# Lead-in of a vision-tower kernel: the first patches and weights loaded in halves, the large constants issued later

## The edit

The load of tile 0's patches and the load of the base row with the patch weights are each cut into two column halves and issued in the order patches, weights, patches, weights; each pair counts on a semaphore of its own, and the first three of tile 0's six products wait for the first pair, the last three for the second. The first weight half carries the base row (192 columns) and three of the six weight blocks. ScalarE issues the second part of the constants only once the first pair has landed. TensorE's zero products go from 19 to 13. The product for the embedding base goes to bank 6 and stands behind tile 0's patch products; TensorE no longer waits for VectorE to have read it.

```diff
--- before.py
+++ after.py
@@ -304,7 +304,8 @@
         late_in = [sem(f"late_in{n}") for n in range(LATE)]
         x_zeros = sem("x_zeros")
         bias_in = sem("bias_in")
-        patch_w_in, attn_w_in, rest_w_in = sem("patch_w_in"), sem("attn_w_in"), sem("rest_w_in")
+        begin_in = [sem("begin_in0"), sem("begin_in1")]
+        attn_w_in, rest_w_in = sem("attn_w_in"), sem("rest_w_in")
         x_in = [sem(f"x_in{n}") for n in range(4)]
         pads_a = sem("pads_a")
         pads_set, fill_set = sem("pads_set"), sem("fill_set")
@@ -438,8 +439,13 @@
                 a, b = _F[name][0], sum(_F[last])
                 sp.dma_start(front[:, a:b], fw[:, a:b]).then_inc(done, 16)
 
-            load_x(0)
-            load_front("bcls", "wpatch", patch_w_in)
+            a, b = _F["bcls"][0], sum(_F["wpatch"])
+            for n in range(2):
+                cols = slice(n * PK * 64, (n + 1) * PK * 64)
+                sp.dma_start(patches(0)[:, cols], xp[0][:, cols]).then_inc(begin_in[n], 16)
+                half = b - PK * D // 2
+                cols = slice(half, b) if n else slice(a, half)
+                sp.dma_start(front[:, cols], fw[:, cols]).then_inc(begin_in[n], 16)
             load_x(1)
             load_x(2)
             load_x(3)
@@ -664,6 +670,7 @@
         def _(act):
 
             act.dma_start(ct[:, 0:NFIRST], cst[:, 0:NFIRST]).then_inc(first_in, 16)
+            act.wait_ge(begin_in[0], 32)
             act.dma_start(ct[:, NFIRST:], cst[:, NFIRST:]).then_inc(consts_in, 16)
 
             act.wait_ge(first_in, 16)
@@ -936,7 +943,7 @@
             dve.wait_ge(first_in, 16)
 
             dve.wait_ge(base_done, 1)
-            dve.tensor_tensor(base[:, :], ps[0][:, 0:D], const("pos"), ALU.add).then_inc(base_ready, 1)
+            dve.tensor_tensor(base[:, :], ps[6][:, 0:D], const("pos"), ALU.add).then_inc(base_ready, 1)
             dve.wait_ge(base_ready, 1)
 
             def embed(g):
@@ -1292,8 +1299,11 @@
                 if g >= 2:
 
                     pe.wait_ge(q_ready, g * 2)
-                pe.wait_ge(x_in[n % 4], (n // 4 + 1) * 16)
+                if n:
+                    pe.wait_ge(x_in[n % 4], n // 4 * 16 + (16 if n % 4 else 0))
                 for k in range(PK):
+                    if n == 0 and k % (PK // 2) == 0:
+                        pe.wait_ge(begin_in[k // (PK // 2)], 32)
                     last = mm(bank[:, D * t:D * t + D], patches(n)[:, 128 * k:128 * k + 128], wpatch[:, k, :],
                               start=(k == 0), stop=(k == PK - 1))
                 last.then_inc(patch_done, 1)
@@ -1302,6 +1312,9 @@
                 if g < 2:
                     for t in range(GT):
                         patch(g, t)
+                        if g == 0 and t == 0:
+                            pe.wait_ge(first_in, 16)
+                            mm(ps[6][:, 0:D], const("who", 2), bcls, start=True, stop=True).then_inc(base_done, 1)
 
             def a2(g):
                 w = A[g]
@@ -1502,12 +1515,8 @@
                 last.then_inc(lg_done, 1)
 
             pe.wait_ge(fill_set, 1)
-            for _ in range(19):
+            for _ in range(13):
                 mm(ps[7][:, 0:96], zeros[:, 0:128], zeros[:, 0:96], start=True, stop=True)
-            pe.wait_ge(first_in, 16)
-            pe.wait_ge(patch_w_in, 16)
-            mm(ps[0][:, 0:D], const("who", 2), bcls, start=True, stop=True).then_inc(base_done, 1)
-            pe.wait_ge(base_ready, 1)
             def ranks(q):
 
                 pe.wait_ge(ohs_ready, q + 1)
```

## The program it belongs to

```python
def tok(x, W, b):                                   # 32 images, 3 x 84 x 84, patches of 16 x 16
    y = conv(x, W, window_strides=(16, 16), padding='VALID') + b      # 25 patches an image, 192 wide
    return y.reshape(Bn, L, Hp * Wp).transpose(0, 2, 1) + pos

h = tok(x, W, b)
h = concatenate([cls_tok, h], axis=1)               # 26 tokens an image
h = h + attn(layernorm(h))                          # 12 heads of 16, causal
h = h + ffn(layernorm(h))                           # rms norm, grouped attention with rope, 16 experts, top 2
```

## The kernel as it stood

| | |
|---|---|
| time, median of 3 runs | 280.55 us (279.51 to 281.08) |
| profiled execution | 281.31 us, span 279.5 us |
| TensorE matmul busy | 245.4 us, 88% of the span |
| VectorE, ScalarE, GpSimd busy | 141.0 us, 91.9 us, 98.6 us |
| mean granted TensorE clock | 0.976 of full speed |
| DMA over the span | 29.63 MB, mean 106 GB/s |

### Its profile

One profiled execution on the slowest core, in us unless ns is written; L12 is line 12 of the kernel. 1 busy time (PEld: TensorE's weight loads), 2 busy tenths in 40 slices (PEclk: granted clock), 3 DMA queues, 4 the chain that ended last, 5 costly groups with the idle time before them and its releaser, 6 DMA issues.

```text
span 279.5 us, 5713 instructions
## 1 busy us (share of the span) xinstructions
PE 245.4 (88%) x2283; PEld 219.5 (79%) x2283; DVE 141.0 (50%) x376; ACT 91.9 (33%) x253; POOL 98.6 (35%) x102
## 2 busy tenths in 40 slices
PE   8988988899798999698999979987999999999910
PEld 8886877788697878687999979877899899996610
DVE  0166935767834766644746775364464333331205
ACT  0928742314523016412612212203333233333400
POOL 4035001296021395021347022217567455522220
PEclk9999999999999999999999979999999999999975
DMA  7603895005001005001000000354999211210036
GB/s 273 276 2 113 331 416 219 0 0 227 2 0 25 0 15 212 2 0 26 0 0 4 0 2 2 76 155 117 370 370 356 88 47 54 59 42 27 18 106 205
DMA packets 11169, 29.63 MB, mean 106 GB/s; under 512 B 1700, under 2 KB 5908, under 8 KB 10884
## 3 DMA queue, kind: packets, MB, share of 16 engines
q1 hardware_dynamic: 8116, 23.74, 23.3%
q0 software_dynamic: 1872, 3.84, 4.7%
q10 hardware_dynamic: 1152, 1.64, 1.7%
HBM read 25.33 MB, written 3.88 MB: 105 GB/s over the span
## 4 chain that ended last, share of the span: by engine, by line
PE 51%; DVE 16%; POOL 14%; issue 11%; ACT 4%; DMA 3%; POOLq 0%; DVEq 0%; ACTq 0%
PE banks L1486 6%; PE banks L1419 5%; PE banks L1615 5%; PE banks L1297 4%; POOL experts L573 4%; POOL parts L634 4%; PE banks L1436 3%; PE banks L1639 3%; PE banks L1609 3%; PE banks L1506 3%; POOL rstd_a L528 2%; DVE experts L908 2%; POOL front L628 2%; PE banks L1345 2%; POOL experts L578 2%
## 5 line engine op out<-in xcount | busy, mean ns | idle before, releaser
L634 POOL DMA_INDIRECT parts<-front,entry_rows x19 | 20.2, 1064 | 31.4 <-DVE front L1235 31.1
L1419 PE MATMUL banks<-experts,front 96*96 96x208 f32 x160 | 29.3, 339 | 1.3 <-DVE experts L1015 1.3
L1419 PEld LDWEIGHTS banks<-experts,front 96*96 96x96 f32 x160 | 25.9, 163 | 4.0 <-DVE experts L1015 2.0
L573 POOL TENSOR_TENSOR experts<-experts 96x416 f32<-96x416 f32 x20 | 23.6, 1187 | 13.3 <-DVE experts L1015 13.3
L1015 DVE TENSOR_TENSOR experts<-banks,constants 96x416 f32<-96x416 f32 x40 | 21.4, 581 | 11.3 <-PE banks L1419 5.9
L528 POOL TENSOR_TENSOR rstd_a<-variance_a,constants 128x2 f32<-128x2 f32 (+1 forms) x8 | 6.9, 860 | 55.5 <-DVE variance_a L901 36.3
L1615 PE MATMUL banks<-probs_by_key,experts 128*128 128x128 f32 x192 | 25.7, 284 | 0.0
L1615 PEld LDWEIGHTS banks<-probs_by_key,experts 128*128 128x128 f32 x192 | 22.6, 191 | 1.9
L628 POOL DMA_INDIRECT front<-moe_in,entry_rows x20 | 19.5, 975 | 12.4 <-issue 5.2
L1287 PE MATMUL banks<-constants 128*128 128x96 f32 x188 | 23.4, 276 | 0.0
L1639 PE MATMUL banks<-experts,probs_by_key 128*128 128x192 f32 (+1 forms) x114 | 22.0, 329 | 0.7 <-ACT probs_by_key L857 0.7
(11 more groups left out here) (208 smaller groups left out, 452.2 us busy)
## 6 DMA issues: line engine op xcount, KB each, us to landing
experts<-wgu SPq DMA_DIRECT2D x6, 768.0 KB, 5.6
experts<-wgu SPq DMA_DIRECT2D x8, 576.0 KB, 9.9
patches<-xp SPq DMA_DIRECT2D x6, 384.0 KB, 5.3
experts<-wdn SPq DMA_DIRECT2D x1, 2304.0 KB, 13.1
experts<-wdn SPq DMA_DIRECT2D x8, 288.0 KB, 6.7
front<-fw SPq DMA_DIRECT2D x1, 1840.0 KB, 6.9
front<-fw SPq DMA_DIRECT2D x1, 776.0 KB, 9.0
attended<-xp SPq DMA_DIRECT2D x2, 384.0 KB, 7.5
```

Of the source, the lines that this page charges most:

```text
L573: pool.tensor_tensor(to, w.tmp[:, n % 2, :, 0], w.tmp[:, n % 2, :, 1], ALU.add).then_inc(rope_add, 1)
L634: pool.indirect_dma_start(parts, bass.IndirectOffsetOnAxis(ent_rows[:, 1, j:j + 1], 0), xy[:, j * D:j * D + D], None).then_inc(y_out, 16)
L1419: last = mm(w.ps[(2, 3, 0)[n % 3]][0:C, CT * e:CT * e + CT], wqk2[:, k, (n + 4) % 5, e, :], real(w.fTb, k), start=(k == 0), stop=(k == 1))
```

## Measured

The edit cost 1.9% of the run time.

The change makes the kernel slower: 285.31 us median (284.32 to 286.94) against 280.03 us for the kernel before beside it, ratio 1.0193 with a 95% interval of 1.0125 to 1.0261. The profiled execution took 284.32 us, with a span of 282.5 us.

A forecast was written before the change was run, and what follows sets the result against it. TensorE bounds the start, then ScalarE's mask fills set the pace: its first phase starts 17.75 - 16.0 = about 1.7 us earlier, and later work moves along. Forecast 278.9 us, range 277.8 to 280.2.

The forecast's parts named there:

- The earlier start: Kernel start: 13 zero products end at about 5.9 us, first halves land near 5 us, tile 0 starts 3.3 us earlier.
- The second pair: Second halves of tile 0's loads (480 KB): follow 1.2 us later, in time for the fourth product.
- the patches of both groups: TensorE's patch products, with the base product of about 0.55 us between the tiles: end about 2.7 us earlier.
- ScalarE as the engine that sets the pace: Before its first phase: 6.8 us of table load and mask fills leave ScalarE free near 16.0 us; TensorE wants it at 15.1.
- the landing of the constants: Large constants on ScalarE's queue: issued at about 5.2 us, landing near 9.2 us at their earlier share, 1.6 later.
- its slower case: Constants land only near 11.5 us behind a full queue, ScalarE's phase starts at 18.4, time 281.2 us; slower given 0.06.
- the attention weights: Load behind the patches: lands at about 12.3 us as before.

The follow-up runs named there:

- second profile of the change: The change measured again with no edit, beside the same runs of the kernel before as the filled wait; 285.34 us, ratio 1.0196.

## Review

### Why the prediction was wrong

The main cause: the large constants, issued by ScalarE only when the first pair of loads has landed, arrive at 12.9 us instead of 7.6. ScalarE must fill mask rows from them before its first phase, so that phase starts at 19.76 us instead of 17.75, and TensorE waits for it. During that wait TensorE's granted clock falls to half (0.50), which lengthens the loss: with the wait filled by throwaway products the kernel took 282.22 us instead of 285.34. With only the late issue taken out and all else of the change kept, the kernel took 279.02 us instead of 285.3. With only the late issue added to the old kernel, it took 281.52 us beside 280.02; the full loss needs the late issue together with a TensorE that is done earlier and so waits longer.

**The earlier start was right.** The prediction had the first pair of halves land near 5 us and tile 0 start 3.3 us earlier. The trace shows 5.21 and 6.06 us (9.21 before), 3.15 us earlier. The second pair was put at about 1.2 us behind the first; its weights landed at about 7.8 us, and TensorE stood idle 0.6 us for them. So the patches of both groups ended about 1.7 us earlier (the transposes behind them started at 15.30 us instead of 16.96) and not 2.7. This term was too large by 1.0 us. It did not set the end in the changed kernel.

**ScalarE as the engine that sets the pace was right, and its own length too.** The prediction counted 6.8 us from the table load to the last fill; the trace has 12.96 to 19.74, 6.8 us.

**The step that failed is the landing of the constants.** It was put at 9.2 us, by the share of the DMA that ScalarE's queue had before, when both queues began together. It was 12.9 us, 7.7 us after the issue. The packets show why the share did not hold. In the old kernel the two queues take about equal turns, 57 packets of one and 53 of the other between 4 and 5 us. In the change SyncE has issued all its first loads by 5.3 us, and from 5 to 9 us the late queue moves 2 packets of 540; it takes part only from about 9 us on. With only the late issue added to the old kernel (at 4.52 us) it was the same: 1 packet of 411 from 5 to 8 us, and 58 of 130 in the next microsecond. In the change with SyncE's loads from tile 2 on held back, the load landed after 4.2 us. A share taken from a stretch in which both queues started together did not hold for a load that joined later.

The Trainium skill, "DMA: Bandwidth & Descriptors", section "Queues, rings and completion order", says that each DMA engine goes round between the queues it has work for, packet by packet. The trace of the old kernel agrees (57 and 53 packets), and so does the change from 10 to 11 us (46 and 46). Counted from the issue on, the rule would not give the 538 and 2 packets from 5 to 9 us, and there the measurement decides. No run here shows at which place the late load waited, or whether the DMA engines had work from it by then.

**The second step that failed is one the sum left out: the idle time of TensorE cost more than its own length.** The prediction took each microsecond of ScalarE's delay as a microsecond of time, also in its slower case (11.5 us for the constants, 281.2 us for the kernel; the phase would by its own 6.8 us be free at 18.3 us, and not at the 18.4 it gave). But the change also lets TensorE finish earlier, so the wait is 4.4 us long where the phase is only 2.0 us late, and in it the granted clock falls from full to 0.50. The two groups of products behind it took 3.06 and 2.50 us instead of 1.62 and 1.31, together 2.6 us more. When the whole wait was filled with 20 products of the identity, the constants landing as late as in the change, the clock stayed at 1.00, the groups took 1.57 and 1.46 us (1.62 and 1.46 in the old kernel, read in the same way), and the kernel took 282.22 us beside 285.34 for the change and 280.68 for the old kernel. So of the 4.7 us that the change lost there, filling the wait brought back 3.1, and 1.5 stayed. The split is rough: by the intervals of the two ratios (1.0196 and 1.0072) the 3.1 us are known to about 2 us, the fill itself held the first group up by 0.6 us, and a second profile of the change shows only 1.5 us lost in the two groups (1.83 and 2.76 us against 1.62 and 1.46, read in that way) where the first shows 2.6.

The Trainium skill, "TensorE: Matmul & The Clock Gate", section "What's actually happening", calls the throttled state the default, which activity releases. This trace agrees in that the clock reads 0.50 after 4.4 us without work and is back at 1.00 from 26 us on, after TensorE has worked again; in between it reads 0.50 with TensorE busy throughout (22 to 24 us).

**The rest of the change does what was forecast, in a smaller size.** With the constants early it gains 1.0 us in the medians (ratio 0.9952, interval 0.9924 to 0.9979), and 1.66 us at ScalarE's first phase. The prediction had 1.7 us for the whole. In the profiled execution 1.64 us of it are still there at about 130 us, so the difference is lost later in the kernel; where was not tried. The prediction also had the attention weights land at about 12.3 us as before; they landed at 13.7 us, which cost nothing, as their first user waited for ScalarE until 20.50.

### What to carry to other kernels

Before delaying a load to make room for a more urgent one, find its first user and that user's slack, and count its landing from all that other queues have already issued, not from the share it had when it was early: here a 439.5 KB load issued 4 us later landed 5.3 us later and ate 3.35 us of slack. Then look at what the wait leaves idle. If TensorE runs dry there, price the half clock behind it as well, and test that with throwaway products in the wait, which here brought back about 3 us in the medians without shortening any dependency.

### What the runs showed of the hardware that was not expected

A load issued into a busy moment on an otherwise empty queue can start late: issued at 5.23 us, it had moved 2 packets by 9 us, and 87 in the next 2 us. With the other queue's later loads held back, a load issued at 5.38 us had moved 9 packets by 7 us and 62 in the next microsecond.

The length of TensorE's idle time did not alone decide whether the clock fell. With 2.33 us of idle time the products behind took their usual 1.62 us; with 2.75 us the clock held for one group of products (1.65 us) and fell for the next (2.56 us); with 3.87 us, in the second profile of the change, the first group took 1.83 us and the second 2.76 us; with 4.44 us it had fallen before the work resumed. In the profiled execution of the kernel before it fell near 164 us (0.50 between 164 and 166 us, with TensorE busy throughout) behind an idle time of 1.35 us; in the changed kernel's the same idle time stands ahead of the same products and it did not.

Products of the same shape (128 x 96 at K = 128) cost 0.188 us a record on average in the first microseconds of the kernel (38 records of zeros in 7.14 us) and 0.118 us later (22 of the identity in 2.59 us), though both stretches show a granted clock of 1.00. The first stretch does not have one pace: in the kernel before, the windows of one microsecond from 2 to 8 us hold 6, 7, 7, 6, 8 and 11 records. No run here says what the first ones wait for.
